# Feed-forward of a vision tower: the routed rows join the mix product as 29 more contraction rows, and the product that scattered them goes

## The diff under test

`d_scatter`, its 0/1 matrix on GpSimd and `d_keep` go. The stationary operand of `d_mix` becomes a tile `mixT` instead of `nT`: the turned tokens, zeroed where a token is routed (`b_unselected`), with 29 more rows that hold a 1 where a token is the j-th routed one (`b_select`), both now on VectorE. The 29 rows of attention output are copied into the moving operand `Wm1` below the pooled row, so one product gives both kinds of token, and `d_merge` adds the normalized input to it. The pooled row's two products move behind `b_output` and add into the same accumulator, so that one copy takes both. Two more zeroed rows precede the 29 (`KA` = 98, `KM` = 127).

```diff
+    KM = KA + TOPK
-    Wm1 = [take(D)[0:KA] for _ in range(2)]
-    Wm0 = W["Wmq"][0:HF, 0]
+    Wm1 = [take(D)[0:KM] for _ in range(2)]
+    Wm0 = W["Wmq"][0:KA, 0]
...
-    sel, selT = ring(TC, TOPK + 1), [take(NT)[0:HF] for _ in range(2)]
-    nsel = halves(KA, TOPK + 1)
+    sel, mixT = ring(TC, TOPK + 1), ring(KM, NT)
+    nsel = ring(KA, TOPK + 1)
...
-    ctxT = halves(KB1, HF)
-    asel = take(D)[0:HF]
-    kept_mix = halves(TC, D)
+    ctxT = halves(KB1, KM)
...
-            sp.dma_start(slotrow[r], slots_d[i].partition_broadcast(HF)).then_inc(f_slot[r], 16)
+            sp.dma_start(slotrow[r], slots_d[i].partition_broadcast(128)).then_inc(f_slot[r], 16)
...
         def d_mix(i, r):
-            pe.wait_ge(a_pw, i + 1)
+            pe.wait_ge(b_mixT, i + 1)
+            pe.wait_ge(b_wo, i + 1)
             pe.wait_ge(a_k, images(i + 2))
-            after(pe, d_kept, i)
+            after(pe, d_h, i)
             for c in range(2):
                 o = psum[0:TC, KB, c * D:(c + 1) * D]
-                mm(o, nT[r][0:HF, 0, c * TC:(c + 1) * TC], Wm0, start=True, stop=False)
-                t = mm(o, nT[r][:, 1, c * TC:(c + 1) * TC], Wm1[r], start=False, stop=True)
+                mm(o, mixT[r][0:KA, 0, c * TC:(c + 1) * TC], Wm0, start=True, stop=False)
+                t = mm(o, mixT[r][:, 1, c * TC:(c + 1) * TC], Wm1[r], start=False, stop=True)
             t.then_inc(d_mix_ps, 1)
-
-        def d_scatter(i, r):
-            pe.wait_ge(d_asel, i + 1)
-            pe.wait_ge(b_selT, i + 1)
-            for c in range(2):
-                t = mm(psum[0:TC, VB, c * D:(c + 1) * D], selT[r][:, c * TC:(c + 1) * TC], asel, start=True, stop=True)
-            t.then_inc(d_sca_ps, 1)
...
         def a_keys(i, r):
             pe.wait_ge(a_nT, i + 1)
-            after(pe, d_kept, i - 1)
+            after(pe, d_h, i - 1)
...
         def a_values(i, r):
-            after(pe, d_h, i - 1)
+            after(pe, b_cm, i - 1)
...
-        def a_pooled(i):
-            pe.wait_ge(b_qblk, i + 1)
-            o = psum[0:KB1, SB, PW:PW + D]
-            mm(o, nsel[0:HF, 0, TOPK:TOPK + 1].broadcast_to([HF, KB1]), W["Wmq"][0:HF, 0], start=True, stop=False)
-            mm(o, nsel[:, 1, TOPK:TOPK + 1].broadcast_to([KA, KB1]), W["Wmq"][:, 1], start=False,
-               stop=True).then_inc(a_pw_ps, 1)
...
-        def b_output(i):
+        def b_output(i, r):
             pe.wait_ge(b_ctx, i + 1)
-            pe.wait_ge(a_pw, images(i + 2))
-            mm(psum[0:HF, SB, WO:WO + D], ctxT[0:HF, 0], W["Wo"][0:HF, 0], start=True, stop=False)
-            mm(psum[0:HF, SB, WO:WO + D], ctxT[:, 1], W["Wo"][0:KB1, 1], start=False, stop=True).then_inc(b_wo_ps, 1)
+            pe.wait_ge(b_qblk, images(i + 2))
+            after(pe, b_wo, i)
+            o = psum[0:KM, SB, WO:WO + D]
+            mm(o, ctxT[0:HF, 0], W["Wo"][0:HF, 0], start=True, stop=False)
+            mm(o, ctxT[:, 1], W["Wo"][0:KB1, 1], start=False, stop=False)
+            mm(o[0:KB1], nsel[r][0:HF, 0, TOPK:TOPK + 1].broadcast_to([HF, KB1]), W["Wmq"][0:HF, 0], start=False, stop=False)
+            mm(o[0:KB1], nsel[r][:, 1, TOPK:TOPK + 1].broadcast_to([KA, KB1]), W["Wmq"][:, 1], start=False,
+               stop=True).then_inc(b_wo_ps, 1)
...
             if live(d): d_turn(d)
-            if live(a): a_pooled(a)
             if live(c): c_downward(c, 0)
-            if live(b): b_output(b)
+            if live(b): b_output(b, 1 - r)
             if live(c): c_downward(c, 1)
...
-        def b_take_output(i):
+        def b_take_output(i, r):
             act.wait_ge(b_wo_ps, i + 1)
-            after(act, d_sca_ps, i)
-            cp(asel, psum[0:HF, SB, WO:WO + D]).then_inc(d_asel, 1)
+            after(act, d_mix_ps, i - 1)
+            cp(Wm1[r][HF:KM], psum[HF:KM, SB, WO:WO + D]).then_inc(b_wo, 1)
...
-        def b_select(i, r):
-            pool.wait_ge(f_slot[r], 16 * (i // 2 + 1))
-            after(pool, d_sca_ps, i - 1)
-            g.tensor_scalar(selT[r], slotrow[r], slot_of, None, ALU.is_equal).then_inc(b_selT, 1)
...
+        def b_select(i, r):
+            dve.wait_ge(f_slot[r], 16 * (i // 2 + 1))
+            after(dve, d_mix_ps, i - 1)
+            v.tensor_scalar(mixT[r][HF:KA, 0], slotrow[r][HF:KA], 0.0, None, ALU.is_equal)
+            v.tensor_scalar(mixT[r][HF:KM, 1], slotrow[r][HF:KM], slot_of[HF:KM], None, ALU.is_equal).then_inc(b_selT, 1)
...
+        def b_unselected(i, r):
+            dve.wait_ge(b_selT, i + 1)
+            dve.wait_ge(a_nT, i + 1)
+            after(dve, d_mix_ps, i - 1)
+            v.scalar_tensor_tensor(out=mixT[r][0:HF, 0], in0=slotrow[r][0:HF], scalar=0.0, in1=nT[r][0:HF, 0],
+                                   op0=ALU.is_equal, op1=ALU.mult)
+            v.scalar_tensor_tensor(out=mixT[r][0:KA, 1], in0=slotrow[r][0:KA], scalar=0.0, in1=nT[r][:, 1],
+                                   op0=ALU.is_equal, op1=ALU.mult).then_inc(b_mixT, 1)
...
-        def d_keep(i, r):
-            dve.wait_ge(d_mix_ps, i + 1)
-            dve.wait_ge(b_n0, i + 1)
-            for c in range(2):
-                t = v.scalar_tensor_tensor(out=kept_mix[:, c], in0=psum[0:TC, KB, c * D:(c + 1) * D], scalar=keep[:, i, c:c + 1],
-                                           in1=n0[r][:, c], op0=ALU.mult, op1=ALU.add)
-            t.then_inc(d_kept, 1)
-
         def d_merge(i, r):
-            dve.wait_ge(d_sca_ps, i + 1)
-            dve.wait_ge(d_kept, i + 1)
+            dve.wait_ge(d_mix_ps, i + 1)
+            dve.wait_ge(b_n0, i + 1)
             after(dve, d_rb, i - 1)
-            v.tensor_tensor(hh[r], psum[0:TC, VB, 0:2 * D].rearrange("p (c n) -> p c n", c=2), kept_mix,
+            v.tensor_tensor(hh[r], psum[0:TC, KB, 0:2 * D].rearrange("p (c n) -> p c n", c=2), n0[r],
                             ALU.add).then_inc(d_h, 1)
...
             if live(nxt) and nxt: a_normalize(dve, nxt, 1 - r)
+            if live(b): b_select(b, 1 - r)
             if live(b): b_context(b)
+            if live(b): b_unselected(b, 1 - r)
             if live(b): b_first_norm(b, 1 - r)
```

More of the change, by code:

```diff
@@ L1521, in feed_forward @@
     slots = take(TOPK)[0:TC]
-    slot_of = take(1)[0:HF]
+    slot_of = take(1)
     own = take(4 * HQ + H1)[0:HF]
@@ L1529, in feed_forward @@
     st_all = take(2 * RF * NI)[0:TC].rearrange("p (i c n) -> p i c n", c=2, n=RF)
-    mean, rs1, rs12, idx, score, share, keep = (st_all[:, :, :, n] for n in (0, 3, 4, 6, 7, 8, 9))
+    mean, rs1, rs12, idx, score, share = (st_all[:, :, :, n] for n in (0, 3, 4, 6, 7, 8))
     assert off[0] <= WEIGHTS_END, off[0]
@@ L1541, in feed_forward @@
     n2T = halves(KB1, NT)
-    slotrow = [take(NT)[0:HF] for _ in range(2)]
-    sel, selT = ring(TC, TOPK + 1), [take(NT)[0:HF] for _ in range(2)]
-    nsel = halves(KA, TOPK + 1)
+    slotrow = [take(NT) for _ in range(2)]
+    sel, mixT = ring(TC, TOPK + 1), ring(KM, NT)
+    nsel = ring(KA, TOPK + 1)
     qblk = take(4 * HQ * TOPK)[0:HF].rearrange("p (k h j) -> p k h j", k=2, h=2 * HQ)
@@ L1555, in feed_forward @@
     TB, SB, VB, KB, L0, L1, U0, U1 = range(8)
-    QA, PW, WO = 64, 128, 320
+    QA, WO = 64, 128
     vectors_loaded, weights_loaded, stats_loaded = sems("f_vectors_loaded", "f_weights_loaded", "f_stats_loaded")
@@ L1564, in feed_forward @@
     a_k_ps, a_k, a_v_ps, a_v = sems("a_k_ps", "a_k", "a_v_ps", "a_v")
-    a_gat_ps, a_nsel, a_q_ps, a_pw_ps, a_pw = sems("a_gat_ps", "a_nsel", "a_q_ps", "a_pw_ps", "a_pw")
+    a_gat_ps, a_nsel, a_q_ps = sems("a_gat_ps", "a_nsel", "a_q_ps")
     b_qblk, b_log, b_max, b_exp, b_inv, b_prob = sems("b_qblk", "b_log", "b_max", "b_exp", "b_inv", "b_prob")
     b_pT_ps, b_pT, b_av_ps, b_cm, b_ctx = sems("b_pT_ps", "b_pT", "b_av_ps", "b_cm", "b_ctx")
-    b_wo_ps, b_selT, b_n0, b_res = sems("b_wo_ps", "b_selT", "b_n0", "b_res")
-    d_asel, d_mix_ps, d_sca_ps, d_kept, d_h, d_rb = sems("d_asel", "d_mix_ps", "d_sca_ps", "d_kept", "d_h", "d_rb")
+    b_wo_ps, b_wo, b_selT, b_mixT, b_n0, b_res = sems("b_wo_ps", "b_wo", "b_selT", "b_mixT", "b_n0", "b_res")
+    d_mix_ps, d_h, d_rb = sems("d_mix_ps", "d_h", "d_rb")
     d_stats, d_mom, d_var, d_rstd, d_n2 = sems("d_stats", "d_mom", "d_var", "d_rstd", "d_n2")
@@ L1651, in prepare_vector @@
             v.tensor_tensor(W["Wq"][HF:KA, 1], made[0], brow["bq"], ALU.add)
-            for r in range(2):
-                v.tensor_tensor(Wm1[r][HF:KA], made[1], brow["bm"], ALU.add)
+            v.tensor_tensor(W["Wmq"][HF:KA, 0], made[1], brow["bm"], ALU.add)
             t = v.tensor_copy(W["Wmq"][HF:KA, 1], made[1])
@@ L1678, in vector_first @@
         v.memset(ctxT[HF:KB1, 0, :], 0.0)
-        v.memset(ctxT[HF:KB1, 1, :], 1.0).then_inc(row_ready, 1)
+        v.memset(ctxT[HF:KB1, 1, 0:KA], 0.0)
+        v.memset(ctxT[HF:KB1, 1, KA:KM], 1.0).then_inc(row_ready, 1)
         dve.wait_ge(stats_loaded, 16 * (nimg // GROUP - 1))
@@ L1706, in load_slots @@
         def load_slots(i, r):
-            after(sp, b_selT, i - 1)
+            after(sp, b_mixT, i - 1)
```

(55 more changed lines are left out.)

## The computation

```python
normed = _ln(hidden_states, g1, b1)
scores = sigmoid(einsum('bld,d->bl', normed, Wr) + br)
_, idx = top_k(-scores, k)                       # k = 29 of 196 tokens
q = (normed @ Wq + bq); kk = (normed @ Wk + bk); v = (normed @ Wv + bv)   # 12 heads
ctx = softmax(q kk^T / sqrt(dh)) v
attn_out = ctx @ Wo + bo                         # wanted at the routed tokens only
w = scores / (sum(scores) + 1e-06)
pooled = einsum('bl,bld->bd', w, normed)
mix_out = (normed + scores[..., None] * pooled[:, None, :]) @ Wm + bm
merged = where(attn_mask[..., None], attn_out, mix_out)
h = hidden_states + merged
n2 = _ln(h, g2, b2)
out = h + gelu(n2 @ W1 + bf1) @ W2 + bf2
```

## The kernel as it stood

| what | value |
|---|---|
| time, median of 3 runs | 4277.36 us (4272.59 to 4281.89) |
| the profiled execution: time, its span | 4280.8 us, 4278.8 us |
| TensorE busy over the span | 4212.4 us (98%) |
| VectorE, ScalarE, GpSimd busy over the span | 2308.1, 2108.9, 1149.7 us |
| stretch 3700 to 4200 us: TensorE, VectorE, ScalarE, GpSimd busy | 500.00, 220.47, 228.07, 144.80 us |
| granted clock of TensorE in that stretch | 1.00 |

### Profiler output for the unedited kernel

How to read it: one execution, slowest core, us unless ns; L and a number is a source line. 1 busy time by engine, 2 the same in 40 slices (tenths; PEclk the granted TensorE clock), 3 DMA queues, 4 the chain that set the end, 5 groups by cost and what they waited for, 6 DMA issues and landing times. The chain is left out here.

```text
span 4278.8 us, 88163 instructions
## 1 busy us (share of the span) xinstructions
PE 4212.4 (98%) x30940; PEld 4010.5 (94%) x30940; DVE 2308.1 (54%) x7026; ACT 2108.9 (49%) x6826; POOL 1149.7 (27%) x1562
## 2 busy tenths in 40 slices
PE   7999999999999999999999999999899999999999
PEld 6899999999999999999999999998899999999999
DVE  4226555646656655665765664666454444444444
ACT  0116655655555555465565565555244444444443
POOL 1003222232232232232223223223133332322322
PEclk8999999999999999999999999999899999999999
DMA  7762121121112112122112111122111111010110
GB/s 216 196 170 58 37 52 27 38 56 31 39 38 49 36 34 56 22 49 49 25 44 52 27 39 45 31 57 41 35 31 28 29 31 31 26 31 27 30 31 19
DMA packets 253337, 209.77 MB, mean 49 GB/s; under 512 B 58618, under 2 KB 239523, under 8 KB 252720
## 3 DMA queue, kind: packets, MB, share of 16 engines
q1 hardware_dynamic: 235470, 187.69, 18.4%
q10 hardware_dynamic: 16128, 11.42, 0.8%
q0 software_dynamic: 1312, 5.04, 0.4%
HBM read 135.53 MB, written 68.52 MB: 48 GB/s over the span
## 5 line engine op out<-in xcount | busy, mean ns | idle before, releaser
L1134 POOL TENSOR_TENSOR arena<-arena 98x392 f32<-98x392 f32 x768 | 646.0, 841 | 2042.8 <-DVE arena L1206 2042.7
L1027 ACT ACTIVATE arena<-banks,arena 98x196 f32<-98x196 f32 x1536 | 638.0, 421 | 643.0 <-DVE arena L1201 639.1
L888 PE MATMUL banks<-arena 96*98 96x196 f32 x3072 | 662.6, 338 | 2.3 <-DMA arena<-bias_rows 2.3
L919 PE MATMUL banks<-arena 98*96 98x196 f32 x3072 | 636.7, 330 | 0.9 <-DVE arena L1211 0.9
L1201 DVE TENSOR_REDUCE arena<-banks 98x2 f32<-98x392 f32 x768 | 425.8, 554 | 276.7 <-PE banks L888 274.8
L888 PEld LDWEIGHTS banks<-arena 96*98 96x98 f32 x3072 | 454.9, 164 | 50.6 <-issue 3.8
L919 PEld LDWEIGHTS banks<-arena 98*96 98x96 f32 x3072 | 441.7, 164 | 5.6 <-DVE arena L1211 1.1
L1211 DVE COPY arena<-banks 98x392 f32<-98x392 f32 x768 | 426.9, 556 | 2.7 <-PE banks L897 2.7
L897 PE MATMUL banks<-sb_ident,arena 98*98 98x98 f32 x3072 | 386.5, 248 | 4.9 <-POOL arena L1134 2.9
L1188 DVE COPY arena<-banks 64x196 f32<-64x196 f32 x384 | 135.6, 353 | 428.9 <-PE banks L876 428.4
L897 PEld LDWEIGHTS banks<-sb_ident,arena 98*98 98x98 f32 x3072 | 325.7, 127 | 37.6 <-POOL arena L1134 6.9
(11 more groups left out here) (253 smaller groups left out, 8950.5 us busy)
## 6 DMA issues: line engine op xcount, KB each, us to landing
arena<-in_xI SPq DMA_DIRECT2D x72, 384.0 KB, 4.0
bias_rows<-arena SPq DMA_DIRECT2D x32, 588.0 KB, 4.1
arena<-bias_rows SPq DMA_DIRECT2D x256, 73.5 KB, 2.6
sum_rows<-arena SPq DMA_DIRECT2D x256, 73.5 KB, 2.5
arena<-sum_rows SPq DMA_DIRECT2D x128, 147.0 KB, 2.5
arena<-h_attended SPq DMA_DIRECT2D x128, 147.0 KB
arena<-h_by_class SPq DMA_DIRECT2D x210, 72.0 KB
h_attended<-arena SPq DMA_DIRECT2D x64, 147.0 KB
```

Source lines behind the costliest of these rows:

```text
L888: t = mm(psum[0:TC, L0 + k % 2, c * NT:(c + 1) * NT], qx[0:KQ, h, c * TC:(c + 1) * TC], kx[0:KQ, h, :], start=True, stop=True)
L919: t = mm(psum[0:KQ, bank_of(pair_use(u)), (k % 2) * NT:(k % 2 + 1) * NT], vx[0:TC, kc, k % H1, :], pT[0:TC, k % 2, kc, :], start=(kc == 0) ...
L1027: e = nc.scalar.activation(prob[0:TC, k % 3, c, :], psum[0:TC, L0 + k % 2, c * NT:(c + 1) * NT], ACT.Exp, bias=nmax[0:TC, k % 3, c:c + 1], ...
L1134: tt(pr, pr, prec[0:TC, k % 3].rearrange("p (c o) -> p c o", o=1).broadcast_to([TC, 2, NT]), ALU.mult).then_inc(prob_ok, 1)
```

## Forecast, written ahead of the run

TensorE was taken to bound the feed-forward; removing the scatter product saves 64 x 0.65 us = 41.6 us, about 1.0%, with no new wait, giving 4235.5 us, range 4226 to 4252 us, chance of faster 0.93.

## On the chip

The kernel now needs 1.0% less time.

The changed kernel takes 4232.15 us (median of 4 runs, 4229.16 to 4238.78), the kernel before 4276.74 us on the same chips: 44.6 us less, a ratio of 0.9898 with a 95% interval of 0.9886 to 0.9911. The profiled execution has a span of 4231.6 us at a mean granted clock of 0.994.

A forecast was written before the change was run, and what follows sets the result against it.

The forecast's parts named there:

- TensorE bounds the stage, and what leaves its queue shortens it: Feed-forward: TensorE waited once, 1.2 us in 900 us, so removed work shortens the step if no wait replaces it.
- The mix product costs nothing more with 127 contraction rows: Mix product on TensorE: it keeps four matmuls of 192 columns with more contraction rows, so nothing is added.
- 41.6 us from 64 times 0.65 us: Scatter product on TensorE: its removal saves 0.65 us an image over 64 images, 41.6 us, about 1.0%.
- The two comparisons, put ahead of the attention's context on VectorE, make TensorE wait for nothing: VectorE ahead of the context: the comparisons, at 0.66 us, leave 0.37 us of slack before the output product, no wait.
- The pooled product, moved behind the output product: TensorE ahead of the output product: moving the pooled products' 0.66 us cuts the context's slack from 1.69 to 1.03 us.
- the strongest way to a slower kernel: Comparisons ahead of the context: at 1.9 us for both, TensorE stands 0.87 us a step, 4291 us; given little weight.
- the 1.51 us of the slow pair of 98x192: Comparisons ahead of the context as slow as a contended VectorE pair: stall of 0.48 us, time 4266 us.
- The slack: Output product: time from VectorE's reduce end to TensorE reaching the product, 1.69 us before, 0.37 us after the moves.
- The zeroing behind the context is free: VectorE after the context: zeroing of about 0.8 us falls where VectorE is idle over half of the time.
- Perhaps half a microsecond less at the end: Drain at the end: without the keep-mask multiplication, VectorE's chain from mix product to second norm shortens, perhaps half a microsecond.

## Afterwards

### Why the prediction was right

The main cause: the two f32 matmuls that scattered the routed rows (98x192 each, four records) held TensorE for 0.65 us in every step of a stage in which TensorE was busy for all of 500 us (3700 to 4200 us). Without them a step takes 18.33 us in place of 18.98 us, and 64 steps give 41.6 us of the 44.6 us measured (4276.74 to 4232.15 us, ratio 0.9898, interval 0.9886 to 0.9911). Taking only this product out of the kernel before gave 4233.4 us, nearly all of the gain; putting a product of the same size, which nobody waits for, back into the changed kernel gave 4274.1 us.

Point by point:

- **TensorE bounds the stage, and what leaves its queue shortens it.** Right. This was read from the waits: one wait of 1.2 us in 900 us. That one stands in the last step ahead of the last mix product, as the pipeline runs empty (it ends at 4247.9 us), and is still there after the change (1.1 us); in the 850 us ahead of it the changed kernel has none.
- **The mix product costs nothing more with 127 contraction rows.** Right. The timeline has the same 0.49 us for each pair of records with 98 and with 127 rows, and starts 0.33 us apart. The weight loads of 98 columns have a median of 165 ns with 98 rows and 164 ns with 127. The Trainium skill, page "TensorE: Matmul & The Clock Gate", section "Step-by-step: what each phase is for", says that the time of a weight load goes by the column count and that the row count K doesn't matter; on the rows these loads agree.
- **41.6 us from 64 times 0.65 us.** Right within the interval (the measured difference is uncertain by about 5 us). Between the mix of the first image and that of the last the two traces differ by 41.1 us: 0.65 us in each of 61 full steps, 39.7 us, and the rest in the first and the last distance, of which the first holds matmuls at half the clock before the change. The further 5.5 us of the profiled pair lie ahead of the first mix product, in stages that the change hardly touches. They aren't ascribed to it: TensorE's granted clock was at 0.50 for some 27 us there before and for some 17 us after (worked out from the stretches of 10 us below), and that length differs from trace to trace. So does the time of one kernel: of ten runs of the changed kernel with the product back the shortest took 4268.3 us at a mean granted clock of 0.996 and the longest 4281.7 us at 0.992. The 3.0 us by which the medians give more than 41.6 us lie within that spread.
- **The two comparisons, put ahead of the attention's context on VectorE, make TensorE wait for nothing.** Right, with a size off: the pair was taken at 0.66 us, that of two operations of 98x192, and took 0.53 us. The pooled product, moved behind the output product, no longer covers the context for 0.66 us, as forecast. With the comparisons made three times, 0.83 us more on VectorE, the kernel took 4263.9 us: 31.8 us more. So the danger named as the strongest way to a slower kernel, comparisons that take long enough to hold up the output product, was real in kind. A pair 0.34 us longer would have begun it. At the 1.51 us of the slow pair of 98x192 that VectorE runs in each step, it would have been 0.98 us longer, and by an estimate from these rows TensorE would have stood for 0.64 us a step, as much as the change saves; the prediction put 0.48 us there. GpSimd was idle at that moment, as the prediction read it: its work in the step ends at 3708.58 us and the comparisons start at 3712.19 us.
- **The slack was read at the wrong mark.** The prediction took the time to the start of the output matmul, and by that mark the changed kernel has 0.50 us. The context is the stationary operand of the output product, and its weight load starts 0.16 us earlier: the slack is 0.34 us. The run with the comparisons made three times bears this out: 0.83 - 0.34 = 0.49 us is the step's growth (18.82 against 18.33 us), where the mark of the matmul would give 0.33 us. The mistake did no harm, since the comparisons left either slack standing; that is luck as much as reading.
- **The zeroing behind the context is free.** Right; it was put at 0.8 us and took 0.54 us, and VectorE has 2.8 us without work behind it.
- **Perhaps half a microsecond less at the end, from the shorter chain on VectorE between the mix product and the second norm.** Of the right size, though the chain is only part of it. From the start of the last mix product to the end of the span it is 22.0 us before and 21.4 us after; 21.7 us in the changed kernel with the two operations of the keep mask put back; 21.8 us in the kernel before without the scatter product, which keeps them; and 22.0 us in the changed kernel with a product put back. So the pair is worth 0.3 to 0.4 us there and a product 0.6 us, and as the two run side by side, both together are worth no more than 0.6 us. In the step before the last mix the pair lengthens the one wait for GpSimd from 1.05 to 1.70 us. In the full steps it is worth nothing: 18.33 us with and without it, with 1.8 us to spare. The kernel with the pair back took 4235.6 us, which the times alone can't tell from the changed kernel's 4232.2 us.

### What to carry to other kernels

Where the waits of an engine are empty over a whole stage, the gain of taking an instruction out is its spacing (start to next start) times the count. Relief of the other engines gave nothing in the full steps here, and about 1 us at most in the last ones, where the pipeline runs empty. Fold a small product into the contraction of another one that has unused rows: 29 more rows were free here, a product of its own was not. Before putting work ahead of a matmul's operand, read the slack to the weight load when the operand is the stationary one, not to the matmul, and subtract what the reordering has already used of it.

### What the runs showed of the hardware that was not expected

The wait for a stationary operand ends at the weight load, which ran 0.16 us ahead of its matmul while the earlier matmuls were still going (3714.12 against 3714.28 us). The Trainium skill, page "TensorE: Matmul & The Clock Gate", section "Step-by-step: what each phase is for", says that the next tile's weights load while this tile's matmul runs; the trace agrees. In the kernel with the comparisons made three times the list of waits put only 0.22 us a step to this wait, where the step grew by 0.49 us.

The records of short comparisons on VectorE overlap: four added ones of 0.25 to 0.32 us each lengthened the queue by 0.83 us, not by the sum of 1.14 us.

The same comparison can take far longer beside GpSimd. In the changed kernel (min, median and max ns):

```profile
L2014 DVE TENSOR_SCALAR arena<-arena x64: 258/259/941, 3059.7 to 4201.7; 2x196 f32<-2x196 f32 x64
```

The long one, of 0.94 us, is the last, at 4201.70 us, while GpSimd worked on an operation of 98x384 (4201.51 to 4202.52 us); in the full steps GpSimd is idle at that point. No run here takes GpSimd's work away by itself, so that it is the cause is not shown.

At the handover from attention to feed-forward TensorE's granted clock falls to 0.50 (1.2 GHz), for some 10 to 34 us in the six traces (an estimate from the mean clock of stretches of 10 us: what it lacks to 1.00, times 20 us, summed up from 3030 to 3090 us). In all six TensorE was busy for 7.0 to 7.5 us of the 10 from 3030 to 3040 us, and the clock fell there or in the next 10 us. The length differs from trace to trace. The stretches of 10 us (window, its length, then busy us of PE, PEld, DVE, ACT, POOL, granted clock, DMA share, GB/s), the kernel before and then the changed one:

```profile
3030.00:3040.00 10.00, 7.13 (x73) 6.64 (x71) 6.79 (x13) 0.43 (x1) 0.00 (x0) 1.00 0.25 75
3040.00:3050.00 10.00, 8.85 (x47) 8.26 (x48) 1.66 (x5) 1.33 (x4) 0.00 (x0) 0.76 0.28 85
3050.00:3060.00 10.00, 7.99 (x33) 7.06 (x32) 1.01 (x4) 2.67 (x9) 3.81 (x7) 0.50 0.00 0
3060.00:3070.00 10.00, 9.51 (x36) 8.61 (x35) 2.93 (x8) 1.37 (x3) 0.00 (x0) 0.50 0.17 38
3070.00:3080.00 10.00, 9.22 (x60) 8.58 (x59) 5.97 (x16) 3.52 (x10) 4.93 (x9) 0.87 0.01 2
```

```profile
3030.00:3040.00 10.00, 7.03 (x61) 6.40 (x60) 5.13 (x11) 0.97 (x2) 0.00 (x0) 0.95 0.40 122
3040.00:3050.00 10.00, 8.26 (x35) 7.30 (x33) 2.27 (x6) 0.93 (x4) 0.00 (x0) 0.50 0.14 40
3050.00:3060.00 10.00, 8.48 (x46) 7.59 (x46) 1.93 (x7) 2.96 (x9) 3.05 (x6) 0.69 0.00 0
3060.00:3070.00 10.00, 7.68 (x51) 7.38 (x50) 6.34 (x18) 2.69 (x10) 2.65 (x6) 1.00 0.15 43
```

In this pair the clock is back sooner after the change. In the changed kernel with the extra product put back the first mix product started at 3069.1 us, in the other three experiments at 3062.0 to 3062.6 us, though no scatter product, nor the one put back for it, has run by then. That it has to do with the clock is neither shown nor excluded by six traces.
